# Row statistics, state-space loads and routing sums moved in a three-stage transformer layer on one core

## The chip, the core and the metric

The kernel runs on one core of one Trainium2 chip. The metric is the device time of one execution in microseconds (us); of the kernel before, three executions took 1901.64, 1901.65 and 1902.29 us, median 1901.65 us. In the rows, PE is the matrix engine (PEld its weight loads), DVE the vector engine, ACT the scalar engine, POOL the general engine, and SPq and POOLq the queues on which SP and POOL issue transfers.

## The reference

One layer over x of 1024 rows (16 sequences of 64) by 512, all float32, in three residual stages:

```
x = x + xattn(layernorm(x), ctx)     # 16 heads of 32; keys and values from 512 context rows per sequence
x = x + mamba(layernorm(x))          # 1024 inner channels, 16 states, 4 taps, dt of rank 64
x = x + moe(layernorm(x))            # 8 experts of 512 -> 1024 -> 512, the best 2 of each row
layernorm(x) = (x - mean) / sqrt(var + 1e-5)      # over the 512 of a row

# mamba: H[t] = exp(delta*A) * H[t-1] + delta*B*xc,  y = (sum over states of H*C + D*xc) * silu(z), out = y @ W_out
#        x_e, z = x @ W_in ; xc = silu(conv(x_e) + b) ; delta, B, C from xc @ W_x
# moe:   a = xin @ W[e] ; b = xin @ V[e] ; y = a * silu(b) @ W_out[e], added to the row with its softmax weight
```

## The kernel before

The residual `xres` stays in SBUF as 8 tiles of 128 rows. The program is a row of blocks; between two blocks all engines meet, so an engine's first instruction of a block stands behind the last of every other in the block before. Inside a block each engine has its own instruction list in the order written, and waits on semaphores that the others raise.

**Attention (L475 to L703).** One `batch(g, ...)` per sequence, 16 in all. Batch g computes scores, softmax and values of sequence g in 8 steps u of two heads, and beside it projects keys and values of sequence g+1 on PE. Every second batch `finish(t)` adds a finished tile t to `xres` (L686). The last two batches stand outside the loop: batch 14 still projects for 15, batch 15 projects nothing. On DVE each step is a row maximum (`row_max`, L645), a copy of the turned probabilities (L652), in steps 4 to 7 the low part of the keys (`k_low`, L279).

**Norm 2 (`norm_phase("n2_", ...)`, L112 to L185).** A block of its own. DVE takes `bn_stats` of the 8 tiles (L132), `bn_aggr` of the 8 (L135), adds epsilon (L137); ACT takes the root (L175, behind a table load), DVE the reciprocal and then each tile's normed rows (L146); PE turns them (L157), ACT copies them out (L180).

**State space (L824 to L1169).** Four quarters of 256 rows. `quarters` interleaves `slot(q, T)`, the preparation of quarter q in 128 places, with `step(q-1, j, n)`, the recurrence of the quarter before: 8 channel blocks j by 16 states n, on DVE a product (L1120) and a scan (L1162), on ACT exp (L1048), on POOL a product with C (L880), on PE their sum (L961). Quarter 0's preparation therefore runs alone. It goes through 8 units u of 128 channels: PE projects x and z of the unit (L898) from `Win`, a double buffer that SP loads per unit in 2 transfers of 256 KB (L832), each unit's load waiting until z of the unit two before is done (`z_mm`); then convolution and gates. After unit 7 come x_dbl (L910), the B and C rows out to memory and back over all partitions (L836, L842), the step sizes delta (L929 to L1090) and their logarithm (L1039, L1101). The loads of the next quarter's units 0 and 1 stand behind the B and C transfers on SP. POOL issues the eight parameter loads (L853 to L856) at the head of this block.

**Norm 3 and routing (L1225, then L1260 to L1368).** Norm 3 is the same function with all tiles kept, the router's products behind each turned tile (L1219), and router and expert weights loaded on SP. Then DVE finds each row's two experts, sums the choices over tiles before (`csel`, L1317 to L1321: 8 adds in a chain), PE sums over rows, DVE sums tiles per expert (`ends`, L1336: 8 adds in a chain) and gets each row's slot; POOL scatters the rows by slot (L1277). The expert stage follows: 23 slot tiles, each against one expert's three matrices.

## Time and profile before

| what | value |
|---|---|
| median of three executions | 1901.65 us |
| the profiled execution: its time | 1899.3 us |
| the profiled execution: its span | 1897.5 us |
| busy share PE, DVE, ACT, POOL | 88%, 73%, 57%, 29% |
| mean granted PE clock (share of full speed) | 0.94 |

The span runs from the first to the last instruction; 1.8 us of the execution lie around it. The shares are means over stages that differ: the page's forty slices show DVE at 9 tenths only in the middle (the recurrence) and PE at 9 in the attention and the expert stage. What matters here are the short stretches between these stages, so the trace is read there in order of time, with what ended each engine's idle time in brackets.

### The profile page before, as it was taken

To read this page: it belongs to the slowest core of one execution; us is meant where nothing else is said; L and a number is where in the kernel's file an instruction comes from. 1 tells how busy PE (TensorE), PEld (TensorE's weight loads), DVE (VectorE), ACT (ScalarE), POOL (GpSimd) and SP (SyncE) were. 2 spreads that over 40 slices of the span, in tenths; PEclk is the share of its full clock that TensorE was granted. 3 is DMA by queue.
4 is the path that set the end of the run, shared out by engine and by line. 5 is a ranking of instruction groups with operands and counts; after the bars stand their busy time and mean duration, and the time that the engine had idled before them with its cause. 6 is when DMAs were issued, how large, how long until landed. Compare 5 with 4: busy or idle time off the path is not lost. (4 is left out here: it accounts for less than half of the span.)

```text
span 1897.5 us, 26951 instructions
## 1 busy us (share of the span) xinstructions
PE 1666.2 (88%) x7634; PEld 1262.3 (67%) x7634; DVE 1381.6 (73%) x2423; ACT 1081.8 (57%) x1945; POOL 547.3 (29%) x705
## 2 busy tenths in 40 slices
PE   6899999999999995788799789778762999999996
PEld 4488888888888873455366366334352788888884
DVE  4255555555565552399999999999953899999995
ACT  3644444444444433666666566555522788888884
POOL 0200000000000002278688678777713011111011
PEclk9999999999999997889899989989965999999998
DMA  5000001000011004410311301200065076455112
GB/s 205 28 28 29 29 28 55 28 28 28 28 57 60 1 1 104 149 53 23 112 34 34 112 24 44 90 0 1 1 232 186 15 240 220 159 161 166 25 30 61
DMA packets 87568, 138.01 MB, mean 73 GB/s; under 512 B 11040, under 2 KB 43952, under 8 KB 87456
## 3 DMA queue, kind: packets, MB, share of 16 engines
q1 hardware_dynamic: 81840, 123.73, 19.2%
q0 software_dynamic: 5648, 13.37, 3.3%
q8 instruction: 31, 0.51, 0.1%
q14 instruction: 49, 0.40, 0.1%
HBM read 225.22 MB, written 20.92 MB: 130 GB/s over the span
## 5 line engine op out<-in xcount | busy, mean ns | idle before, releaser
L880 POOL TENSOR_TENSOR state_C<-state,BC_rows 128x256 f32<-128x256 f32 x512 | 391.4, 765 | 162.2 <-DVE state L1162 152.7
L961 PE MATMUL bankY<-state_C,ident 128*128 128x256 f32 x1024 | 353.9, 442 | 93.3 <-POOL state_C L880 91.0
L1162 DVE TENSOR_TENSOR_SCAN state<-dA,bank_dx 128x256 f32<-128x256 f32 x512 | 346.5, 677 | 11.2 <-DVE bank_dx L1120 6.3
L961 PEld LDWEIGHTS bankY<-state_C,ident 128*128 128x128 f32 x1024 | 179.2, 204 | 246.9 <-POOL state_C L880 212.2
L1048 ACT ACTIVATE dA<-delta,channel_params 128x252 f32<-128x252 f32 x512 | 248.7, 502 | 130.8 <-DVE state L1162 128.5
L645 DVE TENSOR_REDUCE neg_max<-bankS 128x1 f32<-128x512 f32 x128 | 88.4, 691 | 216.9 <-PE bankS L510 211.5
L1120 DVE TENSOR_TENSOR bank_dx<-bank_dx,BC_rows 128x256 f32<-128x256 f32 x512 | 212.0, 414 | 1.1
L247 PE MATMUL bankJ<-Wv_HL,ctxT_HL 128*128 128x512 f32 x768 | 193.8, 403 | 1.5 <-DVE ctxT_HL L260 1.5
L247 PE MATMUL bankJ<-ctxT_HL,Wk_HL 128*128 128x512 f32 x768 | 192.3, 399 | 0.0
L853 POOL DMA_DIRECT2D channel_params<-in_L_attn_A_log x1 | 0.9, 918 | 642.4 <-POOLq L127 642.4
L247 PEld LDWEIGHTS bankJ<-Wv_HL,ctxT_HL 128*128 128x128 f32 x768 | 143.7, 192 | 31.7 <-issue 1.9
L272 ACT ACTIVATE K_stacked<-bankJ,bk 64x512 fp32r<-64x512 f32 x128 | 87.3, 682 | 132.4 <-PE bankJ L247 130.8
L247 PEld LDWEIGHTS bankJ<-ctxT_HL,Wk_HL 128*128 128x128 f32 x768 | 139.8, 189 | 27.3
L1512 PE MATMUL bankB<-weight_pieces_HL,slot_rowsT_HL 128*128 128x512 f32 x552 | 135.8, 403 | 7.0 <-DVE weight_pieces_HL L1627 7.0
L594 ACT ACTIVATE prob<-bankS,neg_max 128x512 f32<-128x512 f32 x128 | 88.0, 687 | 93.8 <-DVE neg_max L645 92.6
L1534 PE MATMUL bankOut<-weight_pieces_HL,hiddenT_HL 128*128 128x512 f32 x552 | 134.7, 401 | 3.7 <-DVE weight_pieces_HL L1627 3.7
L528 PE MATMUL bankO<-V,probT 128*128 128x64 f32 x1024 | 130.2, 271 | 0.0
L1512 PE MATMUL bankA<-weight_pieces_HL,slot_rowsT_HL 128*128 128x512 f32 x552 | 129.0, 390 | 0.0
L528 PEld LDWEIGHTS bankO<-V,probT 128*128 128x128 f32 x1024 | 127.3, 194 | 1.3
L1512 PEld LDWEIGHTS bankB<-weight_pieces_HL,slot_rowsT_HL 128*128 128x128 f32 x552 | 105.0, 194 | 29.2 <-DVE weight_pieces_HL L1627 4.2
L1627 DVE TENSOR_TENSOR weight_pieces_HL<-Woe,weight_pieces_HL 128x1024 fp32r<-128x1024 f32 x92 | 108.4, 1220 | 16.3 <-ACT weight_pieces_HL L1565 16.3
L1534 PEld LDWEIGHTS bankOut<-weight_pieces_HL,hiddenT_HL 128*128 128x128 f32 x552 | 101.6, 190 | 28.0 <-DVE weight_pieces_HL L1627 4.3
(215 smaller groups left out, 2722.4 us busy)
## 6 DMA issues: line engine op xcount, KB each, us to landing
Ve<-in_L_ffn_V SPq DMA_DIRECT2D x25, 2048.0 KB
We<-in_L_ffn_W SPq DMA_DIRECT2D x25, 2048.0 KB
Woe<-in_L_ffn_W_out SPq DMA_DIRECT2D x25, 2048.0 KB
ctx_rows<-in_ctx SPq DMA_DIRECT2D x16, 1024.0 KB, 5.5
Win<-in_L_attn_W_in SPq DMA_DIRECT2D x64, 256.0 KB, 3.0
BC_rows<-bc_scratch SPq DMA_DIRECT2D x16, 1024.0 KB, 10.7
slot_rows_scratch<-zeros SPq DMA_DIRECT2D x23, 258.0 KB, 6.3
slot_rows<-slot_rows_scratch SPq DMA_DIRECT2D x23, 256.0 KB, 2.7
```

The lines of the kernel that those rows point to most:

```text
L247: mm = pe.matmul(bankJ[u % 2][:, :], lhs, rhs, start=(k == l == r == 0), stop=(k == KD - 1 and l == 1))
L528: mm = pe.matmul(bankO[:, u, :], probT[:, u % 2, k, :], V[:, b, k, 64 * u:64 * u + 64], start=(k == 0), stop=(k == KC - 1))
L594: act.activation(prob[:, u % 2, :], bankS[u % 2][:, :], ACT.Exp, bias=nmax[:, b, u:u + 1], accum_out=rsum[:, b, u:u + 1]).then_inc(s_exp, 1)
L645: dve.tensor_reduce(nmax[:, b, u:u + 1], bankS[u % 2][:, :], AX.X, ALU.max, negate=True).then_inc(s_max, 1)
L880: pl.tensor_tensor(hc[:, n % 4, :], hs[:, n % 4, :], BC[:, q % 2, 1, n, :], ALU.mult).then_inc(hc_ok, 1)
L961: pe.matmul(bankY[j % 2][:, 0:QT], ident[:, :], hc[:, n % 4, :], start=(n == 0), stop=(n == N - 1)).then_inc(y_mm, 1)
L1048: act.activation(batches(dA[:, i % NA, :])[:, :, 1:S], batches(delta[:, q % 2, j, :])[:, :, 1:S], ACT.Exp, scale=chan[:, j, n:n + 1]).then ...
L1120: last["bx"][n] = c.count(dve.tensor_tensor(bx[i % NX], dx, BC[:, q % 2, 0, n, :], ALU.mult))
L1162: dve.tensor_tensor_scan(hs[:, n % 4, :], dA[:, i % NA, :], bx[i % NX], 0.0, ALU.mult, ALU.add).then_inc(sc, 1)
L1512: mm = pe.matmul(bank[h][:, :], xT[:, b, l, k, :], ring[:, k, r, 512 * h:512 * h + 512], start=(k == l == r == 0), stop=(k == KD - 1 and l ...
L1534: mm = pe.matmul(bankO[:, :], yT[:, l, j, :], ring[:, c, r, 512 * h:512 * h + 512], start=(j == l == r == 0), stop=(j == JF - 1 and l == 1))
L1627: dve.tensor_tensor(ring[:, k, 1, :], whole_piece(m, buf[m == O_], k), ring[:, k, 0, :], ALU.subtract).then_inc(lo, 1)
```

## The change

Five edits. (1) The statistics of norm 2: a `moments` buffer that outlives the stages; in attention's batch 14 DVE takes `bn_stats` of tile t at the end of a step (`count_x`; steps 0 to 3: tiles 0 to 3, step 4 none, steps 5 to 7: tiles 4 to 6), then `bn_aggr` of those seven (`aggregate_x`) ahead of batch 15. Norm 2 is left with tile 7. (2) The statistics of norm 3: tiles 0 to 4 behind the last step of the recurrence, three ahead of the last gate and two behind it; norm 3 is left with `bn_stats` of tiles 5 to 7 and all eight `bn_aggr`. (3) Norm 2 runs behind the allocation of the state-space buffers, in the state buffer `hs` and the banks `bank_x` and `bank_d`; its block also issues the first two units' `Win` loads (SP) and the eight parameter loads (POOL). (4) SP loads the next quarter's units 0 and 1 ahead of the B and C transfers. (5) In routing, choices are laid out by expert and tile, and each of the two chains of 8 adds becomes one scan; the scan over (expert, tile) restarts at each expert by a mask `keeps` that is zero at its first place. PE and POOL read and write the same as before.

```diff
-        def norm_phase(tag, xnT, keep=None, load=None, use=None, bank=None):
+        def norm_phase(tag, xnT, keep=None, load=None, use=None, bank=None,
+                       xn=None, moments=None, counted=0, aggregated=0, pool_load=None):
...
-                        for t in range(NT):
+                        todo = NT - counted
+                        for t in range(counted, NT):
                             dve.bn_stats(stats[:, t, :], xres[:, t, :]).then_inc(chain, 1)
-                        dve.wait_ge(chain, NT)
-                        for t in range(NT):
+                        if todo:
+                            dve.wait_ge(chain, todo)
+                        for t in range(aggregated, NT):
                             dve.bn_aggr(mv[:, t, :], stats[:, t, :]).then_inc(chain, 1)
...
+                            if count:
+                                count_x((0, 1, 2, 3, None, 4, 5, 6)[u])
...
+                    def count_x(t):
+                        if t is None:
+                            return
+                        dve.wait_ge(y_add, t + 2)
+                        dve.bn_stats(moments[0][:, t, :], xres[:, t, :]).then_inc(moment_ok, 1)
+
+                    def aggregate_x():
+                        dve.wait_ge(moment_ok, NT - 1)
+                        for t in range(NT - 1):
+                            dve.bn_aggr(moments[1][:, t, :], moments[0][:, t, :])
...
-                    batch(B - 2, 0, True, False, fin=NT - 2)
+                    batch(B - 2, 0, True, False, fin=NT - 2, count=True)
+                    aggregate_x()
                     batch(B - 1, 1, False, False)
...
-            norm_phase("n2_", xnT)
...
+            def load_win(sp, u, b):
+
+                for z in range(2):
+                    sp.dma_start(Win[:, b, z, :, :], a["L0_attn_W_in"][
+                        :, ds(z * DI + u * P, P)].rearrange("(k p) n -> p k n", p=P)).then_inc(win_in[b], 16)
+
+            def load_first(sp):
+                for b in range(2):
+                    load_win(sp, b, b)
...
+            norm_phase("n2_", xnT, bank=[v[:, :].rearrange("p (k q) -> p k q", q=P) for v in (bank_x, bank_d)],
+                       xn=hs[:, :, :].rearrange("p a t -> p (a t)").rearrange("p (b d) -> p b d", d=D),
+                       moments=moments, counted=NT - 1, aggregated=NT - 1, load=load_first, pool_load=load_params)
...
-                        with sp.Fori(0, JD // 2) as jj:
+                        with sp.Fori(0, JD // 2 - 1) as jj:
                             for b in range(2):
-                                sp.wait_ge(z_mm, JD * q + 2 * jj + b + 1)
...
+                                sp.wait_ge(z_mm, JD * q + 2 * jj + b + 3)
+                                load_win(sp, 2 * jj + b + 2, b)
+                        if q + 1 < NQ:
+                            for b in range(2):
+                                sp.wait_ge(z_mm, JD * (q + 1) + b + 1)
+                                load_win(sp, b, b)
                         sp.wait_ge(bc_cp, 2 * q + 2)
...
                     quarters(slot, step)
+
+                    def count_x(t):
+                        if t == 0:
+                            dve.wait_ge(o_ad, TQ * (NQ - 1))
+                        dve.bn_stats(moments[0][:, t, :], xres[:, t, :])
+
+                    for t in range(3):
+                        count_x(t)
                     for part in range(2):
                         gate_y(NQ - 1, JD - 1, part)
+                    for t in range(3, 5):
+                        count_x(t)
                     for t in range(TQ):
                         add_out(NQ - 1, t)
...
-                norm_phase("n3_", xnT, keep=xrow, load=load_router, use=logits, bank=bankT)
+                norm_phase("n3_", xnT, keep=xrow, load=load_router, use=logits, bank=bankT, moments=moments,
+                           counted=5)
...
+                    c.link(dve.memset(keeps[:, :, :], 1.0))
+                    dve.memset(keeps[:, :, 0:1], 0.0).then_inc(keep_ok, 1)
+                    dve.memset(sel[:, :, 0:1], 0.0).then_inc(keep_ok, 1)
                     dve.wait_ge(l_mm, 1)
...
-                    tt(sel[:, :, :], one1[:, :, :], one2[:, :, :], ALU.add)
-                    c.link(dve.memset(csel[:, 0, :], 0.0))
-                    for t in range(NT):
-                        ins = dve.tensor_tensor(csel[:, t + 1, :], csel[:, t, :], sel[:, t, :], ALU.add)
-                        if t + 1 < NT:
-                            c.link(ins)
-                    ins.then_inc(sel_ok, 1)
+                    dve.wait_ge(keep_ok, 2)
+                    tt(sel[:, :, 1:].rearrange("p e t -> p t e"), one1[:, :, :], one2[:, :, :], ALU.add)
+                    flat = [v[:, :, :].rearrange("p e t -> p (e t)") for v in (csel, keeps, sel)]
+                    dve.tensor_tensor_scan(*flat, 0.0, ALU.mult, ALU.add).then_inc(sel_ok, 1)
...
-                    for e in range(E):
-                        tt(ends[:, e + 1:e + 2], ends[:, e:e + 1], ntile[:, e:e + 1], ALU.add)
+                    dve.wait_ge(one_ok, 1)
+                    c.link(dve.tensor_tensor_scan(ends[:, 1:E + 1], ones[:, 0:E], ntile[:, :], 0.0, ALU.mult, ALU.add))
```

`load_params`, which POOL runs in norm 2, holds the eight parameter loads word for word as they stood at L847 to L856; each waits for nothing.

DVE at the passage from batch 14 to batch 15 of the attention. Before (K_stacked is the low key part of step 6 and, in the next but one row, of step 7; the last two rows open batch 15):

```order
L279 SCALAR_TENSOR_TENSOR K_stacked<-bankJ,bk,K_stacked 64x512 x2
L652 COPY probT<-bankP 128x512
L279 SCALAR_TENSOR_TENSOR K_stacked<-bankJ,bk,K_stacked 64x512 x2
L645 TENSOR_REDUCE neg_max<-bankS 128x1
L640 SCALAR_TENSOR_TENSOR q_blocks_HL<-Q_doubled,head_parity,q_blocks_HL 128x4x64 x2
```

The same place now, with tiles 5 and 6:

```order
L294 SCALAR_TENSOR_TENSOR K_stacked<-bankJ,bk,K_stacked 64x512 x2
L712 BN_STATS row_stats<-xres 128x6
L668 COPY probT<-bankP 128x512
L294 SCALAR_TENSOR_TENSOR K_stacked<-bankJ,bk,K_stacked 64x512 x2
L712 BN_STATS row_stats<-xres 128x6
L717 BN_AGGR row_mv<-row_stats 128x2 x7
L661 TENSOR_REDUCE neg_max<-bankS 128x1
L656 SCALAR_TENSOR_TENSOR q_blocks_HL<-Q_doubled,head_parity,q_blocks_HL 128x4x64 x2
```

Batch 15's first row maximum has moved behind one `bn_stats` and seven `bn_aggr`.

SP from the end of the attention to quarter 0's B and C transfers, before (the rows between the first branch and COMPARE_AND_BRANCH are a loop of 4 passes, two units each):

```order
L475 UNCONDITIONAL_BRANCH
L825 UNCONDITIONAL_BRANCH
L828 UNCONDITIONAL_BRANCH
L828 ISA
L832 ISA
L832 DMA Win<-in_L_attn_W_in 128x4x128
L832 ISA
L832 DMA Win<-in_L_attn_W_in 128x4x128
...
L828 COMPARE_AND_BRANCH
L836 DMA bc_scratch<-x_dbl 32x256
L842 DMA BC_rows<-bc_scratch 128x2x1024 x4
```

And now (the loop has 3 passes):

```order
L491 UNCONDITIONAL_BRANCH
L198 UNCONDITIONAL_BRANCH
L863 DMA Win<-in_L_attn_W_in 128x4x128 x4
L133 UNCONDITIONAL_BRANCH
L880 UNCONDITIONAL_BRANCH
L883 UNCONDITIONAL_BRANCH
...
L883 COMPARE_AND_BRANCH
L863 DMA Win<-in_L_attn_W_in 128x4x128 x4
L892 DMA bc_scratch<-x_dbl 32x256
L898 DMA BC_rows<-bc_scratch 128x2x1024 x4
```

The four transfers of units 0 and 1 have moved across a block's end into norm 2 (L198 and L133 are that block's edges), and four for the next quarter stand ahead of `bc_scratch`.

## Rows read from the trace of the kernel before

**Rows 1.** Stretches: length, busy time by engine, PE clock, DMA share, GB/s

```profile
812.00:931.00 119.00, 101.69 (x365) 65.56 (x365) 116.57 (x260) 75.48 (x180) 95.41 (x129) 0.93 0.23 72
931.00:961.00 30.00, 20.45 (x49) 9.44 (x50) 28.38 (x65) 18.36 (x34) 19.80 (x24) 0.77 0.00 1
961.00:1384.00 423.00, 359.93 (x1207) 215.72 (x1206) 414.78 (x925) 251.59 (x551) 324.47 (x431) 0.95 0.12 38
```

**Rows 2.** Timeline where batch 15 begins: start, length, engine, line [idle before]

```profile
689.08 1.51 DVE L279 SCALAR_TENSOR_TENSOR K_stacked<-bankJ,bk,K_stacked 64x512 fp32r<-64x512 f32 x2 [0.35 <-ACT K_stacked L272]
...
691.35 0.69 ACT L594 ACTIVATE prob<-bankS,neg_max 128x512 f32<-128x512 f32 x1 [2.30 <-DVE neg_max L645]
```

**Rows 3.** Timeline of norm 2

```profile
720.99 4.84 DVE L132 BATCH_NORM_STATS2 n_stats<-xres 128x6 f32<-128x512 f32 x8 [0.32 <-PEq L475]
721.03 1.28 ACT L175 ACT_TABLE_LOAD   x1 [6.53 <-PEq L475]
725.87 0.64 DVE L135 BATCH_NORM_AGGREGATE n_mv<-n_stats 128x2 f32<-128x6 f32 x8
...
726.75 0.21 ACT L175 ACTIVATE n_std<-n_var_eps 128x8 f32<-128x8 f32 x1 [4.44 <-DVE n_var_eps L137]
...
728.98 0.55 DVE L146 TENSOR_SCALAR n_xn<-xres,n_mv,n_rstd 128x512 f32<-128x512 f32 x1 [0.75 <-PE n_bank L157]
```

**Rows 4.** Timeline of quarter 0's preparation, up to the first step's product

```profile
736.24 0.92 POOL L853 DMA_DIRECT2D channel_params<-in_L_attn_A_log  x1 [642.40 <-POOLq L127]
...
740.10 3.78 PE L898 MATMUL bank_x<-xnT,Win 128*128 128x256 f32 x8 [5.30 <-DMA Win<-in_L_attn_W_in]
...
742.05 0.95 POOL L856 DMA_DIRECT2D Wout<-in_L_attn_W_out  x1
...
748.21 1.89 PE L898 MATMUL bank_z<-xnT,Win 128*128 128x256 f32 x8
...
755.18 3.78 PE L898 MATMUL bank_x<-xnT,Win 128*128 128x256 f32 x8 [5.08 <-DMA Win<-in_L_attn_W_in]
...
764.84 2.00 PE L898 MATMUL bank_x<-xnT,Win 128*128 128x256 f32 x8 [0.37 <-DMA Win<-in_L_attn_W_in]
...
807.41 1.22 PE L898 MATMUL bank_x<-xnT,Win 128*128 128x256 f32 x2 [3.38 <-DMA Win<-in_L_attn_W_in]
...
810.86 0.43 DVE L1111 TENSOR_TENSOR bank_dx<-delta,xc 128x256 f32<-128x256 f32 x1
```

**Rows 5.** The tile `Win`, whole run, who waited for it: us, times

```profile
  PE bank_x L898: 14.1, 4
```

**Rows 6.** Transfers, 700 to 830: size each, median us to landing

```profile
Win<-in_L_attn_W_in SPq DMA_DIRECT2D x24, 256.0 KB, 3.1
BC_rows<-bc_scratch SPq DMA_DIRECT2D x4, 1024.0 KB, 10.1
Wout<-in_L_attn_W_out POOLq DMA_DIRECT2D x1, 2048.0 KB, 11.7
```

**Rows 7.** Timeline of the end of the recurrence and norm 3

```profile
1386.21 0.48 DVE L1128 SCALAR_TENSOR_TENSOR y_sum<-xc,channel_params,bankY 128x256 f32<-128x256 f32 x1 [2.22 <-PE bankY L961]
...
1388.37 0.69 DVE L1141 TENSOR_TENSOR xres<-xres,bank_x 128x512 f32<-128x512 f32 x1 [1.22 <-PE bank_x L936]
...
1392.81 0.58 SPq L1209 DMA_DIRECT2D router_b<-in_L_ffn_router_b  x1
...
1398.97 1.78 PEld L1219 LDWEIGHTS bankB<-router_wT,xnT 128*128 128x128 f32 x8 [0.32 <-ACT xnT L180]
```

**Rows 8.** Transfers, 1385 to 1460

```profile
router_b<-in_L_ffn_router_b SPq DMA_DIRECT2D x1, 4.0 KB, 2.7
```

**Rows 9.** Timeline of the routing chains on DVE

```profile
1421.60 1.57 DVE L1318 TENSOR_TENSOR sel_of_tiles_before<-sel_of_tiles_before,r_sel 128x8 f32<-128x8 f32 x8
...
1425.70 1.52 DVE L1298 TENSOR_TENSOR expert_tile_starts<-expert_tile_starts,expert_tiles 128x1 f32<-128x1 f32 x8
...
1430.53 0.21 DVE L1354 TENSOR_TENSOR_SCAN change_parity<-one_minus_change,expert_change 128x23 f32<-128x23 f32 x1
```

More of the change, by code:

```diff
@@ L140, in _ @@
                         dve.reciprocal(rstd[:, :], std[:, :]).then_inc(chain, 1)
-                        dve.wait_ge(chain, 2 * NT + 1)
+                        dve.wait_ge(chain, todo + 1)
                         for t in range(NT):
@@ L180, in _ @@
                                 act.activation(xnT[:, :, ds(t * P, P)], bank[b][:, :, :], ACT.Copy).then_inc(copied, 1)
+                    if pool_load is not None:
+                        @block.gpsimd
+                        def _(pl):
+                            pool_load(pl)
                     if load is not None:
@@ L652, in copy_probs, with batch @@
                         dve.tensor_copy(probT[:, u % 2, :, :], bankP[:, :, :]).then_inc(p_cp, 1)
-                    def batch(g, b, nxt, nxt2, first=False, fin=None):
+                    def batch(g, b, nxt, nxt2, first=False, fin=None, count=False):
                         row_max(g, b, 0)
@@ L817, in build, with load_params @@
             ADD_OUT = {39: 0, 76: 1}
+            def load_params(pl):
+                with nc.allow_non_contiguous_dma("channel parameters"):
+                    for lo, src in ((0, a["L0_attn_A_log"].rearrange("(j p) n -> p j n", p=P)),
+                                    (CD, a["L0_attn_D"].rearrange("(j p o) -> p j o", p=P, o=1)),
+                                    (CT, a["L0_attn_b_dt"].rearrange("(j p o) -> p j o", p=P, o=1)),
+                                    (CB, a["L0_attn_conv_b"].rearrange("(j p o) -> p j o", p=P, o=1)),
+                                    (CW, a["L0_attn_conv_w"].rearrange("(j p) o k -> p j (o k)", p=P))):
+                        pl.dma_start(chan[:, :, lo:lo + src.shape[2]], src).then_inc(p_in, 16)
+                pl.dma_start(Wx[:, :, :], a["L0_attn_W_x"].rearrange("(j p) n -> p j n", p=P)).then_inc(wx_in, 16)
+                pl.dma_start(Wdt[:, :, :], a["L0_attn_W_dt"].rearrange("r (j p) -> r j p", p=P)).then_inc(wdt_in, 16)
+                pl.dma_start(Wout[:, :, :], a["L0_attn_W_out"].rearrange("(j p) n -> p j n", p=P)).then_inc(wo_in, 16)
+            def load_win(sp, u, b):
[5 more added lines that the diff above has]
+                    load_win(sp, b, b)
             def units(T, first, every):
@@ L1228, in build @@
             names = ("logits", "masked", "eq", "cand", "one1", "one2", "sel", "where_", "q1", "q2")
-            lg, lg2, eq, cand, one1, one2, sel, where, q1, q2 = (sb("r_" + n, [P, NT, E]) for n in names)
-            csel = sb("sel_of_tiles_before", [P, NT + 1, E])
+            lg, lg2, eq, cand, one1, one2, _, where, q1, q2 = (sb("r_" + n, [P, NT, E]) for n in names)
+            sel, csel, keeps = (sb(n, [P, E, NT + 1]) for n in ("sel_by_expert", "sel_of_tiles_before", "not_first_tile"))
             m1, m2, i1, i2, dif, e2, den, p1f, p2f = (sb("r_m%d" % n, [P, NT]) for n in range(9))
```

44 lines of the change are left out of this document (19 added, 25 removed).

## The prediction

> **What bounds the kernel now.** I read the page first: shares of 88, 73, 57 and 29% for PE, DVE, ACT and POOL, and in the forty slices three plateaus, PE in attention and in the expert stage, DVE in the recurrence. So each stage has its own bound, and time taken out of a passage between two stages comes off the total as long as the stage behind it only starts earlier. That condition is what the views by stretch and by order of time are for. The stretches of the recurrence show DVE busy 116.57 + 28.38 + 414.78 = 559.7 of 572 us [rows 1]: it runs on its own engine's instructions and will simply shift. The page's chain of waits leads back from the last instruction through the expert stage on PE to routing's scatter, and that is as far as it reaches; so I read those in the timeline, with what ended each idle time: batch 15's start [rows 2], norm 2 [rows 3], quarter 0's preparation [rows 4], the end of the recurrence and norm 3 [rows 7], routing [rows 9]. In each of them one engine works and the others stand still.
>
> **Edit 1, statistics of norm 2.** In norm 2, DVE's eight bn_stats take 4.84 us and its eight bn_aggr 0.64, 0.605 and 0.08 each [rows 3]. Seven of each go, 4.8 us. But ACT's root cannot start before its table load ends, 721.03 + 1.28 = 722.31, and with one bn_stats, one bn_aggr and the epsilon DVE is ready a little before that. So the root moves from 726.75 to about 722.35: 4.4 us, the table load being late next [rows 3].
> The work comes back in batch 14. Six of its seven bn_stats stand at the end of a step, where DVE waits some microseconds for the projection on PE, and cost nothing; without that cover they would cost 6 × 0.605 = 3.6 us. The seventh and the seven bn_aggr stand behind the last k_low, and there DVE is late: k_low ends at 689.08 + 1.51 = 690.59, the row maximum follows at once, and ACT, idle for 2.30 us, waits for just that [rows 2]; PE's turn of the probabilities queues behind ACT. 0.605 + 7 × 0.08 and two drains of some 0.06 make 1.3 us on the path, in full. Edit 1 is worth 4.4 - 1.3 = 3.1 us.
>
> **Edits 3 and 4, the loads.** The state-space block, whose first POOL instruction stood at 736.24 [rows 4], now opens 3.1 earlier, at 733.1. PE's first product stood at 740.10, after 5.30 us of which most was waiting for `Win`. Now `Win` of units 0 and 1 is asked for at the head of norm 2 (721, plus the 1.3) and at 3.1 us per transfer [rows 6] lies there long before; PE starts at about 733.0.
> Units 0 and 1 took 740.10 to 748.21 + 1.89 = 750.10, 10.0 us, because PE came out of its wait at half pace, 1.2 instead of 2.4 GHz: 3.78 us for a group of eight products, 1.89 two groups later [rows 4]. At full pace two units are four groups, 7.6. Now only the block's edge, about 1 us, lies between norm 2's last product and unit 0, so I expect full pace; 10.0 is the other end.
> The wait for unit 2, 5.08 us at 755.18 [rows 4], came from a transfer that shared the queues with `Wout`. `Wout` was issued at 742.05 and needed 11.7 to land [rows 4, 6], to 753.8. Its eight issues now begin 13.7 earlier, so it lands by 740. Unit 2's load is asked for when z of unit 0 is done, at 733.0 + 3.8 = 736.8, and in an empty queue is there at 739.9, before unit 1 is through (740.6); beside the tail of `Wout` it is later. I bound the wait at 0 and 2 and take 1.5. At half pace it is asked for at about 739, when `Wout` is nearly done, and the wait is 0: the two losses exclude each other.
> Units 2 and 3 took 755.18 to 764.84, 9.7, again after a wait; at full pace 7.6. So unit 4 starts at 733.0 + 7.6 + 1.5 + 7.6 = 749.7 where it started at 764.84: 15.1 earlier. With units 0 and 1 slow it is 750.6, 14.2 earlier; with neither loss 748.2, 16.6 earlier; with both, and unit 2 slow as before, about 754, 11 earlier. I take 14.8. From unit 4 to the first step's product at 810.86, 46.0 us, nothing is changed but the shift [rows 4]: units at PE's pace, then one chain through ACT, DVE and PE.
> The loads ahead of B and C I cost at nothing. PE waited for `Win` four times in the whole run, 14.1 us [rows 5]: at 740.10, 755.18, 764.84 and 807.41 [rows 4]. So there is none in quarters 1 to 3, and the one at 807.41 ends before DVE's product at 810.86, on which the first step hangs. The wait in the code is the same number for each unit as before; only the place on SP's list differs. B and C now queue behind four issues on SP, but those wait for units 6 and 7, done long before x_dbl; 10.1 us to landing [rows 6] leaves quarter 0's B and C some 8 us of cover, which is what a delay would have to use up first.
>
> **Edit 2, statistics of norm 3.** Three bn_stats (1.8 us) fall into DVE's 2.22 us of waiting for PE ahead of 1386.21, two (1.2) into the 1.22 ahead of 1388.37 [rows 7]; the second fits with nothing to spare, so 0 to 0.2 us may show. Norm 3 loses five, 5 × 0.605 = 3.0; its eight bn_aggr and three bn_stats end behind the table load, so DVE stays late. What could be late next is the router: its last transfer is issued at 1392.81 and lands 2.7 later, 1395.5 [rows 7, 8], and its first product, at 1398.97 behind ACT's copy [rows 7], moves to 1395.95. It holds by 0.4 us. I take 3.0, from 2.2 to 3.0.
>
> **Edit 5, routing.** The chains of eight adds take 1.57 and 1.52 [rows 9]; with its memset the first is some 1.65. A scan of 23 places takes 0.21 [rows 9], so one of 8 about 0.2 and one of 72, which no row shows, between 0.21 and the 0.7 to which a scan of 256 would bring it; nearest is the row of 23, and I take 0.3. Gains 1.35 and 1.3, together 2.65, bounds 2.1 and 2.9. The three new memsets stand where DVE waits for POOL's tables. All of it lies on the path: DVE's slots release POOL's scatter, and that the first slot tile.
>
> **Sum.** 3.1 + 11.7 (that is 14.8 with the 3.1) + 3.0 + 2.65 = 20.4 us. The profiled execution took 1899.3 us (its span of 1897.5 and 1.8 around it) and would come to 1878.9; it lies 2.35 below the median of 1901.65, on which the same sum gives 1881.2. I say 1881.
>
> **A rule that speaks against edit 3.** Norm 2's rows of normed tiles take 0.55 us for 512 elements on DVE, about what bn_stats takes for as many, 0.605 [rows 3]; POOL's eight issues took 6.8 us, 736.24 to 743.0 [rows 4], and had DVE nearly to themselves there. Now they run beside norm 2. The Trainium skill, in "SBUF — State Buffer", section "SBUF: two separate sides", says that a transfer issued from the general engine's queue makes no headway while the vector engine runs an instruction in a mode that takes both ports of the pair they share. The row speaks against that mode here, since 0.55 us for 512 is one element at a time; by the rule, if the mode were on, the sum would be rival A's.
>
> **Rivals.**
> A. POOL's issues are held up by DVE's eight tiles, 8 × 0.55 = 4.4 us. Then they end at 729.1 + 4.4 = 733.5, a microsecond after norm 2's own end, and `Wout` lands at 744 instead of 740, so that unit 2 waits about 3 us longer and starts slow (2 us). Price 5 to 6: 1886. For it: nothing in the trace has both at once. Against: the row of 0.55.
> B. Unit 2 keeps its whole wait, or both losses of edit 3 fall together: 14.8 becomes 11, 1885. For it: PE came out of the waits of 5.30, 5.08 and 3.38 us at half pace (the last with 1.22 us for two products) [rows 4]. Against: `Wout` is 13.7 us earlier and the wait had it beside it.
> C. Everything at the upper end: no wait at unit 2, full pace, 16.6 + 3.0 + 2.9: 1879.
> D. The change does only half of what it says: the stage behind a passage was bound by a transfer anyway, so norm 3's and routing's 5.65 vanish in the expert weights. 1887. For it: expert weights are issued in norm 3 too and must be there for the first slot tile. Against: they are issued ahead of routing, and routing's chains run one behind the other on DVE [rows 9].
> E. Slower. The recurrence's ring of DVE, ACT, POOL and PE (three exp buffers, four state buffers) starts in another phase, as PE no longer waits at 807.41, and falls into a slower rhythm. The stretch 931 to 961 shows one: DVE busy 28.38 of 30, 94.6% [rows 1]. If all 559.7 us ran at that share the stage would take 591.7, 19.7 longer, and eat the gain; it decides from there on, and at 93% the stage takes 601.8, 29.8 longer: 1911. Against: that stretch is one logarithm with its table loads, and 97.9% over the stage leaves the ring no room to lag.
>
> **How the numbers follow.** Forecast 0.60 (1879.5 to 1883.5), A 0.08, B 0.13, C 0.10, D 0.06, E 0.03. A measurement of this kernel tells 0.2%, 3.8 us, from no change, so faster begins below 1897.8: all cases but E, less something for what I did not think of. Faster 0.95, same 0.02, slower 0.03. For 8 in 10 I go from 1876 (C, with the 1.3 us in batch 15 hidden as well) to 1887 (D).
>
> **What would show it.** Right: in norm 2 one bn_stats and the root some 0.05 us behind its table load; PE's first product of the state space within 1 us of the block's opening; unit 4 about 15 us earlier and the first product of step 0 as much; norm 3's root 3 us sooner behind the block's opening; two scans in routing of 0.2 to 0.35 us, and 2.65 us less from the first routing instruction to the first scatter. Batch 15's first row maximum 1.3 us after k_low. Wrong: a wait for `Win` of over 2 us at unit 2, units 0 and 1 at half pace, the router's products waiting for a transfer, or fewer than 97% of the recurrence busy on DVE.

## The result, and the profile after

The changed kernel took 1891.17 us, median of four executions (1887.80 to 1893.84), beside 1901.64 for the kernel before: ratio 0.9934, 95% interval [0.9919, 0.9948]. Two later groups of runs, both on one chip, gave 0.9937 [0.9923, 0.9950] and 0.9932 [0.9914, 0.9949]. It is faster by 10.5, 11.7 and 12.8 us in the three medians. I had forecast 20.4 us, 1881, with 1876 to 1887 as the range: about half of the gain is missing.

The profiled execution took 1893.84 us (span 1892.1), only 5.5 below the profiled one of before. So this pair of traces differs by less than the medians do; the section on the recurrence says why. I read the trace of after from landmark to landmark, in the order of the forecast.

Batch 15's start and norm 2, the timeline of after (start, length, engine, line; idle time before and who ended it in brackets), to be held against [rows 2, 3]:

```profile
689.64 1.51 DVE L294 SCALAR_TENSOR_TENSOR K_stacked<-bankJ,bk,K_stacked 64x512 fp32r<-64x512 f32 x2 [0.36 <-ACT K_stacked L287]
...
691.92 0.58 DVE L717 BATCH_NORM_AGGREGATE row_mv<-row_stats 128x2 f32<-128x6 f32 x7
...
693.23 0.69 ACT L610 ACTIVATE prob<-bankS,neg_max 128x512 f32<-128x512 f32 x1 [3.62 <-DVE neg_max L661]
...
722.69 0.69 DVE L139 BATCH_NORM_STATS2 row_stats<-xres 128x6 f32<-128x512 f32 x1 [0.32 <-PEq L491]
722.73 1.28 ACT L185 ACT_TABLE_LOAD   x1 [6.53 <-PEq L491]
...
724.02 0.21 ACT L185 ACTIVATE n_std<-n_var_eps 128x8 f32<-128x8 f32 x1
```

Both halves of edit 1 stand as forecast. ACT waits 3.62 us for the first row maximum where it waited 2.30: 1.32 more, forecast 1.3. The root starts 1.29 behind its table load, right at that load's end; it stood 5.72 behind [rows 3]: 4.43 sooner, forecast 4.4.

Now the passage on which most of the forecast hung, the end of norm 2 and the opening of the state-space block, with the groups of eight products at units 0, 2 and 4:

```profile
728.91 1.08 POOL L858 DMA_DIRECT2D Wout<-in_L_attn_W_out  x1
...
732.32 0.60 ACT L190 ACTIVATE xnT<-bank_dt 128x512 f32 x1
742.10 1.28 ACT L1023 ACT_TABLE_LOAD   x1 [9.18 <-PEq L133]
742.11 0.12 POOL L905 MEMSET x_padded<- 128x24 f32 x1 [12.12 <-POOLq L904]
...
742.44 3.75 PE L944 MATMUL bank_x<-xnT,Win 128*128 128x256 f32 x8 [10.26 <-ACTq L1020]
...
752.27 1.99 PE L944 MATMUL bank_x<-xnT,Win 128*128 128x256 f32 x8 [0.26 <-DMA Win<-in_L_attn_W_in]
...
760.42 1.99 PE L944 MATMUL bank_x<-xnT,Win 128*128 128x256 f32 x8 [0.97 <-DMA Win<-in_L_attn_W_in]
...
807.23 0.68 DVE L1208 TENSOR_TENSOR_SCAN state<-dA,bank_dx 128x256 f32<-128x256 f32 x1
```

Norm 2's last copy ends at 732.92, and then no engine does anything for 9.18 us. Then all four start within 0.4 us, ACT and POOL at 742.1, PE and DVE at 742.4 and 742.5. The wait is put down to sequencers (PEq, POOLq, ACTq), that is to the block's edge, and not to a transfer that an instruction asked for. Unit 2 waits 0.26 us where it waited 5.08 [rows 4], so the contention that edit 3 was to remove is gone (`Wout` has landed before the block opens); but unit 4 starts at 760.42, 4.4 us sooner instead of 15.

The transfers of this stretch, 715 to 760 (size, us from issue to landing):

```profile
Wout<-in_L_attn_W_out POOLq DMA_DIRECT2D x1, 2048.0 KB, 12.4
Wdt<-in_L_attn_W_dt POOLq DMA_DIRECT2D x1, 256.0 KB, 7.9
```

`Wout` is issued at 728.91 and lands 12.4 later, at 741.3. The block opens 0.8 us after that.

The end of the recurrence to routing's first scatter, timeline of after:

```profile
1390.51 1.28 ACT L185 ACT_TABLE_LOAD   x1 [8.13 <-PEq L879]
...
1393.27 0.21 ACT L185 ACTIVATE n_std<-n_var_eps 128x8 f32<-128x8 f32 x1 [1.48 <-DVE n_var_eps L147]
...
1396.24 1.78 PEld L1275 LDWEIGHTS bankB<-router_wT,xnT 128*128 128x128 f32 x8 [0.33 <-ACT xnT L190]
...
1418.99 0.31 DVE L1378 TENSOR_TENSOR_SCAN sel_of_tiles_before<-not_first_tile,sel_by_expert 128x72 f32<-128x72 f32 x1
...
1421.81 0.17 DVE L1394 TENSOR_TENSOR_SCAN expert_tile_starts<-ones,expert_tiles 128x8 f32<-128x8 f32 x1
...
1424.69 1.09 POOL L1334 DMA_INDIRECT slot_rows_scratch<-xn_rows,slot_of_choice  x1 [8.92 <-DVE slot_of_choice L1400]
```

The router's first product waits for ACT's copy alone, as before [rows 7]. The scans take 0.31 and 0.17 us (forecast 0.3 and 0.2). From the last scan of the recurrence to this scatter, 1383.58 to 1424.69, it is 41.1 us, where before it was 46.6 (1383.34 to 1429.92): 5.5 gained, forecast 5.65.

### The profile page after: what moved, and what is told of

Same layout as the page of the kernel before. It is cut to its first block and busy times, and to the rows that moved or that the text cites. A ratio compares the mean times of both kernels' runs of the same rounds, so it can differ in the third digit from the quotient of the medians.

```text
span 1892.1 us, 26892 instructions
## 1 busy us (share of the span) xinstructions
PE 1680.0 (89%) x7634; PEld 1271.1 (67%) x7634; DVE 1384.1 (73%) x2411; ACT 1081.0 (57%) x1945; POOL 543.9 (29%) x705
## 5 line engine op out<-in xcount | busy, mean ns | idle before, releaser
L1007 PE MATMUL bankY<-state_C,ident 128*128 128x256 f32 x1024 | 363.9, 456 | 85.4 <-POOL state_C L926 82.4
L1007 PEld LDWEIGHTS bankY<-state_C,ident 128*128 128x128 f32 x1024 | 188.3, 211 | 240.7 <-POOL state_C L926 194.3
L1591 PEld LDWEIGHTS bankOut<-weight_pieces_HL,hiddenT_HL 128*128 128x128 f32 x552 | 101.5, 190 | 28.1 <-DVE weight_pieces_HL L1684 4.0
```

The lines of the kernel that those rows point to most:

```text
L1007: pe.matmul(bankY[j % 2][:, 0:QT], ident[:, :], hc[:, n % 4, :], start=(n == 0), stop=(n == N - 1)).then_inc(y_mm, 1)
L1591: mm = pe.matmul(bankO[:, :], yT[:, l, j, :], ring[:, c, r, 512 * h:512 * h + 512], start=(j == l == r == 0), stop=(j == JF - 1 and l == 1))
```

## Experiments

The runs came in groups, each on one chip with its own runs of the kernel before (medians 1905.72, 1903.54 and 1905.41 us); every gain below is against its own group. Theory D says that POOL, at a block's end, waits until the loads issued from its own queue have landed. Theory C says that the recurrence's length follows PE's granted clock and not the change. The recurrence of a quarter is read in four stretches of 32 steps; the preparation of the next quarter runs beside it, and its time-step products (PE's products for the step sizes delta) stand beside the last steps of quarters 0, 1 and 2.

**The changed kernel again.** No edit.

> The changed kernel a second time, for its trace and for the spread of its time (first: 1887.8 to 1893.8, with granted clocks of 0.942 to 0.928). Theory C, the clock: the 5 us that the recurrence lost (first scan 4.8 us earlier than before, last scan 0.2 later) were lost where TensorE was granted 1.2 GHz while the time-step products of the next quarter stood beside the sums of y; where the low stretches fall is not fixed by the program, so this trace has them elsewhere, the recurrence takes anything from 571 to 577 us, and a run with a higher mean clock is shorter. Rival O, the order: the new order of loads or buffers costs the recurrence its 5 us by itself; then the loss stands again at the same three places (the end of quarters 1, 2 and 3, about 1.3, 2.1 and 1.8 us) and the stage takes 576 whatever the clock.

1894.06 us against 1905.72. `Wout` was issued at 727.11 and landed 11.3 later, at 738.4; the block opened at 739.18, 0.8 behind it. The recurrence took 576.0 us, with the long stretches in the same three places, the fourth stretch of quarters 0, 1 and 2, as rival O expected. So one half of what C expected did not come: the places are not random. Nor was an execution with a higher mean clock shorter in this group: 1892.71 and 1894.13 us at 0.941 and 0.938, 1891.84 at 0.935.

**Without POOL's drain at norm 2's end.**

```diff
-                with nc.Block() as block:
+                with nc.Block(no_gpsimd_drain=quiet) as block:     # quiet=True for norm 2 alone
```

> The changed kernel, but norm 2's block ends without draining POOL's own DMA queue; all loads stay where they are. Theory D, the drain: the state-space block opened at 742.1 instead of about 733 because POOL, at the end of norm 2's block, waits until the loads issued from its own queue have landed, Wout last (issued at 728.9, landed 12.4 us later, at 741.3). Without it PE's first product of the state space stands at 733 to 734; Wout still lands at about 741, so unit 2 waits 0 to 3 us for Win; all in all 7 to 9 us less: 1883 (1880 to 1886). Rival P, POOL is busy until 741 working out the descriptors of these loads: it comes to the block's end as late as before, the block opens at 740 to 742, 1891.

1887.52 us, 18.2 below before: 0.9901 [0.9886, 0.9916]. That is 6.5 below the changed kernel of this group, a little less than the 7 to 9 expected. POOL, PE and the transfer in its trace:

```profile
728.96 1.08 POOL L858 DMA_DIRECT2D Wout<-in_L_attn_W_out  x1
733.47 0.12 POOL L905 MEMSET x_padded<- 128x24 f32 x1 [3.42 <-POOLq L904]
```

```profile
733.79 3.63 PE L944 MATMUL bank_x<-xnT,Win 128*128 128x256 f32 x8 [1.56 <-ACTq L1020]
...
742.80 1.99 PE L944 MATMUL bank_x<-xnT,Win 128*128 128x256 f32 x8 [0.20 <-DMA Win<-in_L_attn_W_in]
```

```profile
Wout<-in_L_attn_W_out POOLq DMA_DIRECT2D x1, 2048.0 KB, 10.6
```

The block opens at 733.47, while `Wout` lands at 739.6. POOL was therefore not busy; it only waited. P falls, D stands. Unit 2 waits 0.20 us: PE was at half pace in unit 0's first group (3.63 us), and when unit 2's load was asked for, at 739.2, `Wout` was nearly done, as the forecast had said of that case.

**`Wout` issued by SP, the seven small loads still by POOL.**

```diff
-                pl.dma_start(Wout[:, :, :], ...).then_inc(wo_in, 16)      # load_params
+                sp.dma_start(Wout[:, :, :], ...).then_inc(wo_in, 16)      # load_first, behind Win
```

> The changed kernel, but Wout, 2 MB of the 2.8 MB of POOL's loads, is issued by SP behind the first four Win transfers; the seven smaller loads stay on POOL. Theory D: only POOL's own loads are waited for; the last is now Wdt, issued at 728.4, which lands between 731 and 736.3 (7.9 us after its issue when it shared with Wout); the block opens at 733 to 736.8 and the time is 1882 to 1887. Rival T, a block's end waits for, or is slowed by, any transfer still under way, whoever issued it: Wout lands at about 735 to 741 and the block opens behind it. Rival P: opens some 2 to 8 us earlier, in proportion to the descriptors that POOL still has to work out.

1890.10 us, 15.6 below before: 0.9917 [0.9903, 0.9930]. The 1882 to 1887 expected was missed: it is 4.0 below the changed kernel of this group, which itself stood higher, at 1894.06. POOL's and SP's timeline, and the transfers:

```profile
726.81 0.55 POOL L857 DMA_DIRECT2D Wdt<-in_L_attn_W_dt  x1
735.93 0.12 POOL L905 MEMSET x_padded<- 128x24 f32 x1 [8.57 <-POOLq L133]
```

```profile
723.21 0.51 SPq L868 DMA_DIRECT2D Wout<-in_L_attn_W_out  x1
```

```profile
Wout<-in_L_attn_W_out SPq DMA_DIRECT2D x1, 2048.0 KB, 14.7
Wdt<-in_L_attn_W_dt POOLq DMA_DIRECT2D x1, 256.0 KB, 8.4
```

POOL's last own load, `Wdt`, lands at 735.2; the block opens at 735.9. SP's `Wout` is still under way until 737.9 and does not hold the edge, so rival T (any transfer holds the edge) falls.

**`Wout` alone back at the head of the state-space block, on POOL.**

```diff
-                pl.dma_start(Wout[:, :, :], ...).then_inc(wo_in, 16)      # load_params, in norm 2
+                    pl.dma_start(Wout[:, :, :], ...).then_inc(wo_in, 16)  # first in the state-space block
```

> The changed kernel, but Wout alone goes back to the head of the state-space block, still on POOL. Theory D: the block opens when Wdt has landed, 733 to 736.8, as with Wout on SP; but then Wout shares the queues with Win of unit 2, as it did before the change, and PE waits 2 to 5 us for it at unit 2 and comes out at half pace: 1885 to 1890. If the block opens at 740 to 742 although Wout is not yet asked for, D is wrong as to the landing, and what holds the edge is something that the small loads do, too.

1888.79 us, 16.9 below before: 0.9907 [0.9892, 0.9922]. `Wdt` was issued at 728.55 and landed 5.7 later, at 734.2; POOL's next instruction stands at 735.21. D again. Unit 2 waited 1.38 us and not the 2 to 5 expected, and PE came out of it at full pace. Unit 0 ran slowly here (3.75 and 2.84 us a group), which put unit 2 some 2.7 us later; that this is the whole reason is not shown.

**Edits 2 and 5 alone**, on the kernel before.

> The kernel before with edits 2 and 5 alone: five of norm 3's statistics at the end of the recurrence, and the two scans of routing. By the forecast 3.0 + 2.65 = 5.65 us; in the trace of the changed kernel norm 3's root stands 2.96 sooner behind its block's opening, and the first scatter 5.2 us sooner against the last scan. So 5.2 to 5.7 less than before in the median, 0.27 to 0.30 per cent. Rival, the expert weights (the stage behind is bound by a transfer, so this gain vanishes): 0 to 2 us.

1896.52 us, 7.0 below before: 0.9960 [0.9947, 0.9973], that is 5.1 to 10.1. From the recurrence's last scan (1388.12) to the first scatter (1429.25) 41.1 us. The 5.65 of the forecast is there and is not given back in the expert stage; rival D of the prediction falls. The recurrence of this kernel, which has the loads of before, took 576.0.

**The changed kernel with the loads where they stood before** (edits 1, 2 and 5).

> The changed kernel with all loads where they stood before: edits 1, 2 and 5. By the forecast 3.1 + 5.65 = 8.75 us less than before; by the trace of the changed kernel, in which batch 15's first row maximum came 1.3 us later against k_low and norm 2's root 4.4 sooner against its block, 8 to 8.7. The changed kernel itself was 10.5 and 11.7 us below before, so the loads moved ahead bring only some 2 to 4 us of the 11.7 that I gave them. Rival O (the order of the loads costs the recurrence 4 to 5 us): this kernel is then 8 below before with a recurrence of 571 to 572 in its trace, and the changed kernel's loads must have gained 7.

1894.02 us, 9.5 below before: 0.9947 [0.9933, 0.9962]. Forecast 8.75. The whole changed kernel is 10.5 to 12.8 below, so in it the loads moved ahead bring some 1 to 3 us of the 11.7 that I had given them (the time from norm 2's table load to the first scan, the ruler used below, says 87.1 - 84.0 = 3.1).

**All eight parameter loads on SP.**

```diff
-                        pl.dma_start(chan[...], src).then_inc(p_in, 16)   # likewise Wx, Wdt, Wout; run by POOL in norm 2
+                        sp.dma_start(chan[...], src).then_inc(p_in, 16)   # called from load_first, behind Win
```

> The changed kernel, with all eight parameter loads issued by SP in norm 2, behind the first four Win transfers; POOL issues none there. Theory D: nothing of POOL's is under way at the block's end, so the state-space block opens within 1 us of norm 2's last copy, as in the run without the drain (733.4), and PE's first product stands at 732 to 734. Time as there, 18 us below before, 16 to 20. The small strided loads may take SP longer than POOL; they must land before ACT's exponential of the first parameters, which would wait for them. Rival T (a block's end waits for all transfers): opens at 738 to 742 and is 11 to 12 below before.

1883.87 us, 19.7 below before: 0.9897 [0.9882, 0.9913]. SP, POOL and PE around the edge:

```profile
731.90 0.57 SPq L858 DMA_DIRECT2D Wout<-in_L_attn_W_out  x1
733.54 1.28 ACT L1024 ACT_TABLE_LOAD   x1 [0.42 <-PEq L133]
733.54 0.12 POOL L906 MEMSET x_padded<- 128x24 f32 x1 [640.51 <-POOLq L133]
733.87 1.97 PE L945 MATMUL bank_x<-xnT,Win 128*128 128x256 f32 x8 [1.50 <-ACTq L1021]
...
743.89 2.96 PE L945 MATMUL bank_x<-xnT,Win 128*128 128x256 f32 x8 [2.87 <-DMA Win<-in_L_attn_W_in]
```

The edge takes 0.42 us on ACT, with 2 MB in flight. Here units 0 and 1 do run at full pace, 1.97 and 1.89 us a group as I had forecast; and unit 2 then meets the tail of `Wout` and waits 2.87 us, near twice the 1.5 that I took.

**As that, `Wout` asked for behind quarter 0's B and C.**

```diff
+                        if q == 0:                        # in SP's loop, behind the B and C transfers
+                            sp.dma_start(Wout[:, :, :], ...).then_inc(wo_in, 16)
```

> As the run with all parameter loads on SP, but Wout, which is not needed before quarter 1's steps, is asked for by SP behind quarter 0's B and C instead of in norm 2. There, PE waited 2.9 us for Win at unit 2 (asked for at 737.8 beside Wout, landed at 743.9) and came out of it at half pace, some 1.8 us more. My forecast's terms for this place: without Wout beside it a pair of Win loads takes 3.0 us, so unit 2 finds its weights at 741, when unit 1 ends. Theory D with the forecast's other terms: unit 2 waits under 0.5 us, the first scan stands 4 to 5 us sooner than there (796 instead of 800.6), and the time is 23 to 25 us below before. Rival W, Win's own 3 us behind the release of its buffer are the bound: unit 2 still waits 1 to 2 us, and the gain is 1 to 3 us.

1882.75 us, 22.7 below before: 0.9884 [0.9865, 0.9903]; the lowest of all, though its interval overlaps that of the run above, which stood on another chip. Its products:

```profile
732.95 3.65 PE L946 MATMUL bank_x<-xnT,Win 128*128 128x256 f32 x8 [1.50 <-ACTq L1022]
...
742.34 1.99 PE L946 MATMUL bank_x<-xnT,Win 128*128 128x256 f32 x8 [0.56 <-DMA Win<-in_L_attn_W_in]
...
750.20 1.99 PE L946 MATMUL bank_x<-xnT,Win 128*128 128x256 f32 x8 [0.69 <-DMA Win<-in_L_attn_W_in]
```

Unit 2 waits 0.56 us: the truth lies between the two expectations. With nothing beside it, a load asked for when z of the unit two before is done still comes about half a microsecond late. The first scan stood at 799.44, 1.2 us sooner than in the run above and not 4 to 5, and 1.1 of that lies ahead of norm 2. From norm 2's table load, unit 4 starts 1.7 us sooner than there, although this execution ran unit 0's first group at half pace (3.65 us against 1.97); behind unit 4 it loses 1.6 again, with the sixteen products of x_dbl in 6.40 us against 5.38.

**The kernel before, for its recurrence.**

> The kernel before once more, for a trace of its recurrence beside the other runs of this group. The first trace of before has the recurrence at 571.3 us; five traces of changed kernels have it at 575.3 to 576.4, all with 108 to 124 us at 1.2 GHz in it, where that trace of before has 74. Theory C, the clock: this is the chip's and the execution's, not the change's; here the recurrence of before takes 573 to 577 if the granted clock of the run is near 0.93, and loses its time in the last quarter of each of quarters 1 to 3 (stretches of 32 steps that took 41.0 at their best and 42.4 to 43.2 in the changed kernels). Rival O, the order of the changed kernel costs it 4 to 5 us: the recurrence takes 571 to 572 here, too, with 41.0 in these stretches, while e6 has 575 or more.

1902.93 us, ratio 1.000. Its trace, of an execution of 1900.52, has the recurrence at 571.4, as its first trace did. That alone would speak for rival O; what decides between C and O stands in the next section.

**The changed kernel with narrow sums of y beside the time-step products.** It leaves out part of y.

```diff
+                        few = 64 if q < NQ - 1 and n > 0 and D0 <= N * j + n < D0 + DUNIT * JD else QT
-                        pe.matmul(bankY[j % 2][:, 0:QT], ident[:, :], hc[:, n % 4, :],
+                        pe.matmul(bankY[j % 2][:, 0:few], ident[:, :], hc[:, n % 4, 0:few],
```

> The changed kernel, but beside the time-step products (steps 86 to 109 of each of quarters 0 to 2, the first of each sixteen apart) PE sums only 64 of y's 256 columns; this leaves out part of y, and DVE's, ACT's and POOL's work is unchanged. Theory C, the clock by way of PE: at 1.2 GHz three steps ask PE for 3 x 1.13 + 1.22 = 4.6 us where DVE's scans take 3.7, so PE is late, the softplus on ACT with it and the exponentials behind that, and DVE waits; at 2.4 GHz they ask for 2.8 and nobody waits. With the narrow sums PE keeps up at either clock: the fourth stretch of 32 steps in quarters 1 and 2 takes 41.0 and in quarter 0 at most 41.7, the recurrence 571 to 572 even with over 100 us of it at 1.2 GHz, and the time is 2 to 5 us below the changed kernel of this group. Rival: the long stretches come from something else that goes with the clock (transfers, DVE itself): they stay at 42.4 to 43.2 whenever the clock is low, the recurrence at 574 to 576.

1892.04 us beside 1892.58 for the changed kernel: no gain, and the recurrence took 574.5, not 571 to 572. My expectation missed. The granted clock in the recurrence went down to 0.86; the time-step products for quarter 1 ran at 1.2 GHz, 1.22 us a pair, and ACT still waited for them. In this trace the third stretch of 32 steps of quarters 0 to 2 got longer by 0.5 us and the fourth shorter by about 1. So a lack of PE throughput explains part of the loss at most.

**The changed kernel a third time.**

> The changed kernel a third time, beside the other two of this group on the same chip. By theory D the state-space block opens 0.5 to 1 us behind the landing of Wout, wherever that falls (741.3 and 742.1 in the first trace); by theory C the recurrence is 574 to 577 if over 100 us of it run at 1.2 GHz, and 571 to 572 if under 80. 10 to 12 us below before.

1892.58 us against 1905.41. `Wout` issued at 727.78, landed 10.8 later, at 738.6; the block opened at 739.36, 0.8 behind. The recurrence took 575.4. The gain of 12.8 us lies a little over the 10 to 12 expected.

## The recurrence, and why one pair of traces misleads

In the first pair of traces the recurrence took 571.3 us before and 576.4 after. The row of the 512 scans gives its first and last start, here in before, in the changed kernel, in edits 2 and 5 alone, and in the kernel with all loads on SP (durations in ns: min/median/max):

```profile
L1162 DVE TENSOR_TENSOR_SCAN state<-dA,bank_dx x512: 664/676/694, 812.0 to 1383.3; 128x256 f32<-128x256 f32 x171
```

```profile
L1208 DVE TENSOR_TENSOR_SCAN state<-dA,bank_dx x512: 657/674/689, 807.2 to 1383.6; 128x256 f32<-128x256 f32 x171
```

```profile
L1202 DVE TENSOR_TENSOR_SCAN state<-dA,bank_dx x512: 661/674/687, 812.1 to 1388.1; 128x256 f32<-128x256 f32 x171
```

```profile
L1209 DVE TENSOR_TENSOR_SCAN state<-dA,bank_dx x512: 659/674/689, 800.6 to 1372.0; 128x256 f32<-128x256 f32 x171
```

The third has the loads of before and takes 576.0; the fourth has SP's new order, norm 2 in the state buffer and every other edit, and takes 571.4. So neither the order of the loads nor the reuse of buffers sets the length: rival O falls. What goes with it is PE's granted clock, here over 800 to 1385 of each trace:

| trace | recurrence | clock 800 to 1385 |
|---|---|---|
| before, before again, all on SP | 571.3, 571.4, 571.4 | 0.93, 0.92, 0.93 |
| edits 1, 2 and 5 | 573.9 | 0.90 |
| changed kernel, three traces | 576.4, 576.0, 575.4 | 0.89, 0.90, 0.89 |
| no drain, `Wout` on SP, `Wout` back, `Wout` late | 576.4, 575.3, 576.0, 575.9 | 0.90 each |
| edits 2 and 5 | 576.0 | 0.90 |
| narrow sums | 574.5 | 0.86 |

Where the time goes is seen in the stretch 1060 to 1090, beside quarter 2's time-step products, before and after (busy us of PE, PEld, DVE, ACT, POOL; then the clock):

```profile
1060.00:1090.00 30.00, 21.79 (x62) 9.61 (x62) 29.93 (x75) 18.58 (x47) 19.72 (x24) 0.95 0.39 138
```

```profile
1060.00:1090.00 30.00, 25.18 (x56) 12.41 (x56) 29.17 (x71) 16.64 (x42) 17.52 (x22) 0.69 0.13 55
```

And beside quarter 1's time-step products in after, rows of PE, ACT and DVE:

```profile
925.73 1.22 PE L975 MATMUL bank_dt<-x_dbl,Wdt 64*128 64x256 f32 x2
926.88 2.93 PE L1007 MATMUL bankY<-state_C,ident 128*128 128x256 f32 x6
```

```profile
926.99 0.47 ACT L1065 ACTIVATE yz<-bank_dt,channel_params 128x256 f32<-128x256 f32 x1 [2.73 <-PE bank_dt L975]
...
927.71 0.50 ACT L1094 ACTIVATE dA<-delta,channel_params 128x252 f32<-128x252 f32 x1
```

```profile
928.30 0.69 DVE L1208 TENSOR_TENSOR_SCAN state<-dA,bank_dx 128x256 f32<-128x256 f32 x1 [0.46 <-DVE bank_dx L1166]
```

PE is at 1.2 GHz, a pair of time-step products takes 1.22 us (0.70 at 2.4 GHz), and ACT waits 2.73 for it. Behind this wait on ACT stand the exponentials of the next scans, and DVE's scan starts 0.46 late (the profile names DVE's own product; the other operand is ACT's exponential of 927.71, done at 928.21). Three such places cost 1.3, 2.1 and 1.8 us in that trace. In before the clock happened to be up at two of them.

One part of the loss can be named: DVE's product of delta and xc for the last channel block of quarters 0 to 2 takes 0.95 to 0.96 us in 28 of the 39 fourth stretches of the thirteen traces and 0.41 to 0.44 in the other 11, which are those of the three short recurrences and two of edits 1, 2 and 5. Three times 0.53 is 1.6 of the 5.0 us, and 1.6 of the 3.1 that are left with narrow sums. POOL's product stands beside it (933.08, 0.82 us, under DVE's at 933.23 in after); in the second trace of before it is POOL's that is long, 1.16 us at 938.19, and DVE's takes 0.42. Why the two meet so is not shown.

That the low clock goes with the longer recurrence is shown; how the rest of the cost divides between PE's throughput and the wait behind the products is not, and the run with narrow sums only says that throughput is not the whole. Why the clock is low just there in ten of thirteen traces is open. Leaving the narrow sums aside, seven of the eight traces with the loads moved have the long form; of the four without, two are short, one is long and one between. That is too little to say that the change makes it likelier. The medians hold no sign of it: the next section accounts for them without it. In the last group each kernel has executions at a high clock, 1898.22 and 1901.29 us at 0.940 and 0.939 for the one before, 1887.88 and 1888.73 at 0.944 for the changed one; the three profiled executions of the changed kernel were at 0.928 to 0.935.

## Why the prediction was half right

A ruler that leaves out the drift of the stages ahead is the time from norm 2's table load on ACT to the first scan. It is 91.0 and 91.2 us in the two traces of before, 91.4 with edits 2 and 5, 87.1 with edit 1 added, 84.5, 83.8 and 83.6 in the changed kernel, 80.3 and 80.8 with `Wout` on SP or put back, 77.4 without the drain, 77.2 with all loads on SP and 77.1 with `Wout` late. My terms give 91.0 - 4.4 - 11.7 = 74.9.

- **Edit 1, right.** 1.32 and 4.43 against 1.3 and 4.4. Over all traces norm 2's table load stands at 721.2 on average in the three without edit 1 and at 722.3 in the ten with it: 1.2 later.
- **Edits 3 and 4, the step that failed: "the block's edge, about 1 us".** I took the edge from rows in which POOL had been idle for 642 us [rows 4], and moved eight POOL loads in front of it. The edge then lasted 9.18, 8.26 and 7.78 us on ACT in the three traces of the changed kernel, ending 0.8 us behind `Wout`'s landing each time. I had reckoned this landing ("by 740") only against unit 2's own weights. Taking the drain away brings the ruler from 84.0 to 77.4: 6.6 us, and 6.5 in the medians of one group. It is less than the edge itself (7.8 to 9.2 us against 0.46). Up to unit 4 the edge's whole price comes back: unit 4 starts 28.1 us behind the table load, where it started 36.6 to 37.7 behind it. Behind unit 4, 2.3 us go again (49.3 us to the first scan against 46.8 to 47.0), where PE ran at the lower clock sooner: x_dbl's products took 6.36 us and not 5.14 to 5.38, and the time-step products were at 1.22 us a pair from the second pair on, not from the fourth.
- **Units 0 and 1.** I expected full pace across a short edge. It came in the run with all loads on SP (edge 1.5 us on PE); at the same edge two other executions ran the first group at half pace, 3.63 and 3.65 us. There the two units took 8.8 us, between my 7.6 and 10.0.
- **Unit 2.** The wait fell from 5.08 to 0.26, but not by my reckoning: the block opened only when `Wout` had landed. Without the drain it was 0.20, by the branch that I had named for half pace. At full pace it was 2.87, above my bound of 2: there SP issued `Wout` at 731.90, while the bound was made for POOL's issue, 13.7 ahead of 742.05, so 728.4.
- **Units 2 to 3 and on.** A pair took 8.15 us in after (752.27 to 760.42) and 7.86 with `Wout` late, not 7.6: each load comes about half a microsecond late even alone. I had taken the 3.1 us of one transfer; the second of a unit's two lands 3.5 to 4.2 us after the first is asked for (748.74 to 752.23 at unit 2 of after, 756.18 to 760.37 at unit 4). The rest between 77.1 and my 74.9 lies behind unit 4, with `Wout` late: 49.2 us from there to the first scan where I carried over 47.2 from before. So "nothing is changed but the shift" held in the changed kernel (46.8 to 47.0), and not in the three runs whose x_dbl products took 6.36 to 6.40 us: 49.3, 49.3 and 49.2.
- **The cross-quarter loads, right.** In after PE's products wait for `Win` 1.4 us in three places, all in quarter 0; none of quarter 1's waits.
- **Edits 2 and 5, right.** 5.46 on average against 5.65, between 5.3 and 5.6 in each of the eleven traces that have them, and 7.0 [5.1, 10.1] in the run with these two alone.
- **Rival A, not for POOL.** POOL's eight issues took 723.10 to 729.99, 6.89 us, beside DVE's normed tiles, and 6.8 alone [rows 4]. The rule that I weighed, of the Trainium skill, "SBUF — State Buffer", section "SBUF: two separate sides", has such a load make no headway while the vector engine runs in a mode that takes both shared ports; POOL's issues were not held up here. I had read 0.55 us as one element at a time and so as a sign against that mode, but the rows do not show this: two tiles in a row from 727.23 on take 1.01 us in before, so they start 0.46 apart, and bn_stats of as many elements 0.605 apart. And DVE was held, which I had not weighed: in the seven traces in which POOL issues loads beside the eight tiles the longest of them took 0.96 to 0.97 us, in the six others none took over 0.55. Norm 2 lost half a microsecond by it at most: 10.0 to 10.2 us from the table load to the last copy in these seven, and 9.7 and 9.9 with SP as the issuer. POOL's issues were over at 729.99; the Trainium skill says in "Perfetto Trace Analysis", section "Per-engine timelines", that the end the profiler shows for such a load is that of the descriptors and not of the data. The trace agrees: `Wout` lands 11.3 us after the end of its issue.
- **The range.** Its lower end, 1876, does not follow from the case that I named for it: 22.5 and 1.3 off 1901.65 are 1877.9. The miss lies at the other end, so nothing hangs on it.
- **Rival E, in small.** The recurrence does have a slower rhythm, worth 5 us and not 20, and it comes with the granted clock of an execution.

The account by stages, changed kernel against before: +1.2 ahead of norm 2, 91.1 - 84.0 = 7.1 less up to the first scan, 5.5 less behind the recurrence, the stage from the first scatter on 0.3 longer (467.4, 468.2 and 468.6 against 467.6 and 467.9). The sum is 11.1 less, with the recurrence left equal; the medians say 10.5 to 12.8.

## What to carry to other kernels

Before a transfer is moved ahead over a block's edge, ask on whose queue it stands: here the edge waited for POOL's own loads to land, 8 to 9 us, and not for SP's; the same loads issued by SP gave nearly the whole gain. An edge's price read where an engine had nothing under way does not hold once something is. And where executions differ in their granted clock, one pair of traces can be off by half the effect: compare landmarks in several traces, and medians.

## What the hardware showed that I had not expected

POOL's first instruction in the state-space block came 0.7 to 1.0 us after its last load had landed, in six traces with landings from 734.2 to 741.3, while 2 MB issued by SP did not hold the edge. DVE's normed tiles of 128x512 took up to 0.96 us beside POOL's issues of loads, and 0.55 without them or with SP as the issuer. The eight loads cost SP no more than POOL: issued from 725.40 to 732.5 in all, 7.1 us, where POOL took 6.89. PE's granted clock from 800 to 1385 was 0.92 to 0.93 or 0.89 to 0.90 with the same work, and 27 executions of the kernel before on one chip ran from 1899.6 us at 0.939 to 1906.5 at 0.928.
